# Packed attentions: order of the plain products, the turn of the maxima and the repeats

### What does this kernel compute?

```python
# L1x
logits = jnp.einsum('bhqd,bhkd->bhqk', q, k) * SCALE
masked = jnp.where(mask, logits, -1000000000.0)
weights = jax.nn.softmax(masked, axis=-1)
weights = weights * mask.astype(weights.dtype)
denom = jnp.maximum(weights.sum(axis=-1, keepdims=True), 1e-09)
weights = weights / denom
out = jnp.einsum('bhqk,bhkd->bqhd', weights, v)
# L1f
scores = jnp.einsum('bqhd,bkhd->bhqk', q, k) / math.sqrt(dh)
attn = jax.nn.softmax(scores, axis=-1)
out = jnp.einsum('bhqk,bkhd->bqhd', attn, v)
```

### Which lines change?

On TensorE the second half of a round's plain products (`natural(nr, 1)`) moves from the end of the round to behind `values` and ahead of `turn_max`, of the repeats and of `turn_out`; for the first two items `turn_max` stays ahead of it, and the second half of the last round of the head goes behind the first `scores`. VectorE's order follows: from the third item on three of the four `stat` come before `with_max`, for the first two items one. In L1x the repeat of the queries comes a round later, and of the value products two stand before the first repeat where three stood; the others are spread over the head, and ScalarE's copies of them move along. In L1f the second group's keys are repeated in the round of its queries. GpSimd waits at two places of its splits until a spread of maxima by VectorE is done.

```diff
@@ class Packed
+        self.ahead = 1 if mask else 2
+
+    def repeats_keys(self, g, c):
+        return (c + 1) // (B * self.keys // 512) if g > 1 else 0
@@ pe_packed
+        FILL_BEHIND = {(0, 0): (5, "S3"), (0, 1): (6, "T1"), (1, 0): (7, "T0"), (2, 0): (8, "T1")}
...
-                if nr < a.lead and a.mask and part == 0:
-                    pe_fill_value(pe, 6 + nr, ("S3", "T0", "T1")[nr])
-                elif nr < a.lead:
+                if a.mask and (nr, part) in FILL_BEHIND:
+                    pe_fill_value(pe, *FILL_BEHIND[nr, part])
+                elif nr < a.lead - part:
...
             if a.mask:
-                pe_fill_value(pe, 5, "T1")
-            spare(pe, "S0", 1 if a.mask else 4)
+                pe_fill_value(pe, 4, "T0")
+            else:
+                spare(pe, "S0", 4)
             for r in range(-a.lead, a.rounds + 2):
+                nr, turned = r + a.lead, (r + 1) // rpi if (r + 1) % rpi == 0 else NG * B
...
                 if 0 <= r < a.rounds:
                     scores(r)
-                if r + a.lead < a.rounds:
-                    natural(r + a.lead, 0)
+                if r == 0:
+                    natural(nr - 1, 1)
+                if nr < a.rounds:
+                    natural(nr, 0)
+                if r < -1:
+                    natural(nr, 1)
...
                 if 1 <= r <= a.rounds:
                     values(r - 1)
-                if (r + 1) % rpi == 0 and 0 <= (r + 1) // rpi < NG * B:
-                    turn_max((r + 1) // rpi)
-                g, q = divmod(r + a.lead + 2, B * rpi)
+                if turned <= 1 and r >= -1:
+                    turn_max(turned)
+                if r >= 0 and nr < a.rounds:
+                    natural(nr, 1)
+                if 1 < turned < NG * B:
+                    turn_max(turned)
+                g, q = divmod(r + a.lead + a.ahead, B * rpi)
                 if 1 <= g < NG and q < 2:
...
                     for c in range(halves):
-                        if q == (c + 1) // halves:
+                        if q == a.repeats_keys(g, c):
...
                     turn_out(g - 1)
-                if r + a.lead < a.rounds:
-                    natural(r + a.lead, 1)
@@ pe_l1x
             pe_fill_value(pe, 2, "S3")
-            pe_fill_value(pe, 3, "S0")
-            pe_fill_value(pe, 4, "T0")
+            pe_fill_value(pe, 3, "T1")
@@ act_packed
             if a.mask:
-                act_fill_value(act, 5)
+                for n_ in range(3, 9):
+                    act_fill_value(act, n_)
             for r in range(-a.lead, a.rounds + 2):
-                if a.mask and r < 0:
-                    act_fill_value(act, 6 + r + a.lead)
@@ packed (VectorE)
+                    turned = (r + 1) // rpi if r >= -1 and (r + 1) % rpi == 0 else NG * B
+                    before_max = 1 if turned <= 1 else 3
                     if nr < a.rounds:
-                        stat(nr, 0)
-                        stat(nr, 1)
-                    if (r + 1) % rpi == 0 and 0 <= (r + 1) // rpi < NG * B:
-                        with_max((r + 1) // rpi)
+                        for i in range(before_max):
+                            stat(nr, i)
+                    if turned < NG * B:
+                        with_max(turned)
+                    if nr < a.rounds:
+                        for i in range(before_max, 4):
+                            stat(nr, i)
+                        if (nr + 1) % rpi == 0 and nr // rpi < DVE_SPREADS:
+                            spread(nr // rpi)
...
-                    if nr < a.rounds:
-                        stat(nr, 2)
-                        stat(nr, 3)
-                        if (nr + 1) % rpi == 0 and nr // rpi < DVE_SPREADS:
-                            spread(nr // rpi)
@@ GpSimd, splits of the value products
+                if k in (3, 5):
+                    pool.wait_ge(sem("L1x.m16"), 1 + k // 5)
                 pool.tensor_tensor(VL[:, n // 2, half], V32[k % len(V32)], VH[:, n // 2, half], ALU.subtract)\
                     .then_inc(sem("L2.vsplit"), 1)
```

More of the change, by code:

```diff
@@ L1518, in _ @@
             act_fill_value(act, 2)
-            act_fill_value(act, 3)
-            act_fill_value(act, 4)
             act_packed(act, L1X)
```

### What did one profiled run look like?

The page is one execution under the profiler, slowest core; times in us unless marked ns, Lnnn a source line. Parts: engine busy times, 40 slices in busy tenths (PEclk is TensorE's granted clock), DMA queues, the critical chain, the costliest instruction groups (busy, mean ns, idle before and its releaser), DMA issues.

```text
span 541.1 us, 13280 instructions
## 1 busy us (share of the span) xinstructions
PE 506.2 (94%) x4897; PEld 295.4 (55%) x4905; DVE 434.8 (80%) x1217; ACT 340.5 (63%) x683; POOL 263.3 (49%) x289
## 2 busy tenths in 40 slices
PE   8889999998999799998899899989999999999996
PEld 4355566567853233343334467636666667855584
DVE  7999999998685888736876899888888887698533
ACT  5698888888347366644663777738888888214012
POOL 7957777777734734400132734127767766100100
PEclk9999999999999899999999999999999999999959
DMA  9660000001030000000002021000000011000000
GB/s 231 126 190 15 1 2 3 1 2 42 18 141 0 2 0 2 3 1 0 2 1 79 21 79 58 2 1 2 1 3 1 2 33 49 1 0 2 1 0 21
DMA packets 24083, 15.42 MB, mean 28 GB/s; under 512 B 8083, under 2 KB 22230, under 8 KB 23894
## 3 DMA queue, kind: packets, MB, share of 16 engines
q1 hardware_dynamic: 24022, 14.60, 9.8%
HBM read 14.33 MB, written 0.26 MB: 27 GB/s over the span
## 4 chain that ended last, share of the span: by engine, by line
PE 58%; DVE 17%; issue 16%; ACT 6%; POOL 3%; DVEq 0%; POOLq 0%; ACTq 0%
PE pspair L515 9%; PE psO L530 5%; PE psM L471 5%; PE psS L501 4%; PE psO L729 3%; PE pspair L501 3%; PE pspair L704 3%; PE pspair L1006 2%; ACT PP L1348 2%; PE psS L381 2%; DVE nmx L1835 2%; DVE Zt L1720 2%; PE psS L678 1%; PE psS L978 1%; PE pspair L549 1%
## 5 line engine op out<-in xcount | busy, mean ns | idle before, releaser
L515 PE MATMUL pspair<-ident,PP 128*128 128x128 f32 x512 | 82.2, 283 | 2.0 <-ACT PP L1348 1.7
L515 PEld LDWEIGHTS pspair<-ident,PP 128*128 128x128 f32 x512 | 54.2, 141 | 29.7 <-issue 20.2
L530 PE MATMUL psO<-V,PP 128*128 128x64 f16 x1536 | 65.7, 193 | 2.6 <-DVE Oall L1767 2.0
L530 PEld LDWEIGHTS psO<-V,PP 128*128 128x128 f16 x1536 | 60.0, 98 | 7.8 <-DVE PP L1727 2.9
L1414 ACT ACTIVATE PP<-pspair 128x1024 f32<-128x1024 f32 x48 | 46.5, 1021 | 25.7 <-PE pspair L715 25.5
L1727 DVE TENSOR_TENSOR PP<-pspair,PP 128x512 f16<-128x512 f32 x66 | 45.4, 687 | 17.3 <-ACT PP L1332 17.3
L1348 ACT ACTIVATE PP<-scores_m,nm 128x512 f32<-128x512 f32 x64 | 46.5, 726 | 5.4 <-DVE nm L1711 5.4
L2433 POOL TENSOR_TENSOR PP<-acc,one 128x512 f16<-128x512 f32 x32 | 33.3, 1040 | 33.7 <-ACT acc L1330 33.7
L2422 POOL TENSOR_TENSOR ln_rs<-ln_ve,minus_half 128x4 f32<-128x4 f32 x10 | 10.3, 1032 | 80.6 <-DVE ln_ve L1617 77.4
L2433 POOL TENSOR_TENSOR PP<-y_sb,one 128x512 f16<-128x512 f32 x30 | 31.2, 1040 | 21.2 <-ACT y_sb L1330 21.2
L1332 ACT CAST PP<-pspair 128x512 f16<-128x512 f32 x66 | 38.3, 580 | 0.9 <-PE pspair L515 0.9
(11 more groups left out here) (600 smaller groups left out, 1256.3 us busy)
## 6 DMA issues: line engine op xcount, KB each, us to landing
W<-in_L_ffn_W SPq DMA_DIRECT2D x16, 256.0 KB, 2.9
bigw<-in_L_xattn_w_q SPq DMA_DIRECT2D x2, 512.0 KB, 6.7
bigw<-in_L_xattn_w_kv SPq DMA_DIRECT2D x1, 1024.0 KB, 4.7
V<-in_ctx SPq DMA_DIRECT2D x1, 512.0 KB, 4.4
bigw<-in_L_xattn_w_v SPq DMA_DIRECT2D x1, 512.0 KB, 5.7
mask_b<-in_mask_BxS_ff SPq DMA_DIRECT2D x1, 512.0 KB, 7.3
bigw<-in_L_xattn_w_k SPq DMA_DIRECT2D x1, 512.0 KB, 5.8
bigw<-in_L_xattn_w_o SPq DMA_DIRECT2D x1, 512.0 KB, 4.1
```

What stands on the lines that cost most here:

```text
L515: mm = pe.transpose(bank[f"T{j % 2}"][:, k * P:(k + 1) * P], Pb[j % 4][:, k * P:(k + 1) * P], ident[:])
L530: mm = pe.matmul(bank["O"][:, (j % UPH) * a.dv:(j % UPH + 1) * a.dv], (PTH, PTL)[ppart][j % 4][:, k * P:(k + 1) * P], (VH, VL)[vpart][:, b ...
```

### How fast was the old version?

| | |
|---|---|
| time, median of 3 runs | 537.09 us (537.09 to 538.93) |
| the profiled execution's own time | 543.02 us |
| its span | 541.1 us |
| granted TensorE clock, mean | 0.983 |
| TensorE busy | 506.2 us (94%) |
| VectorE busy | 434.8 us (80%) |
| ScalarE busy | 340.5 us (63%) |
| GpSimd busy | 263.3 us (49%) |

### What happened to the run time?

Slower: a run takes 0.65% more time than it did.

| | before | changed |
|---|---|---|
| median | 538.72 us (42 runs, 535.40 to 544.66) | 541.94 us (42 runs, 540.72 to 552.67) |
| the profiled execution's own time | 543.02 us | 542.99 us |
| its span | 541.1 us | 541.1 us |
| granted TensorE clock, mean | 0.983 | 0.987 |
| L1f, from the first repeat of the queries to the addition of its output | 40.60 us (251.88 to 292.48) | 46.68 us (251.87 to 298.55) |

The changed kernel is slower: the ratio of its time to that of the kernel before is 1.0065, with a 95% interval of 1.0047 to 1.0083, or about 3.5 us (0.0065 x 538.7). The ratio leaves out executions more than 1.5% above the fastest of their kernel, among them four of the changed kernel at 551 us and above. The two profiled executions have the same span and would by themselves say "no change". The rows of the granted clock show why they mislead.

What follows compares the result with a forecast made beforehand. No engine was taken to be at its limit; the order of the in-order engines and the ring of three banks set the pace. 537.1 - 0.2 (L1x) + 1.5 (L1f) = 538.4 us, range 533.5 to 541.5.

Steps and rivals of the forecast that it cites:

- The first repeat in L1x comes earlier by one value product, 0.8 us: Head of L1x: the first repeat comes one value product earlier, an estimated gain of 0.8 us.
- In L1x the turned round hangs on the second maximum, and 0.25 us are saved in three rounds: Turned rounds of L1x: the turn takes the second plain product's bank, mask products follow at once; 0.25 us saved in three rounds.
- The turned output waits for the third maximum, 0.7 us; the repeat of the queries moves into a plain round, 0.6 us: Rounds of L1x: both lengthen two rounds each, by 0.7 us and 0.6 us, together 2.6 us on.
- The other ending: Both attentions: ring waits hide behind ScalarE's exponentials, about 533 us; faster by over 0.5% was given 0.30.
- The first scores of L1x come 4.5 us earlier, and 2.1 us stay: Head of L1x: first scores some 4.5 us earlier; plain products paid in the next two rounds, leaving about 2.1 us.
- The spread no longer runs beside GpSimd's splits, 1.4 us: Head of L1x: VectorE's spread no longer runs beside GpSimd's splits; 1.4 us back for its first instruction and its neighbour.
- L1f's repeats and turned outputs wait, 0.3 us in five rounds, 1.5 us: Rounds of L1f: both wait for the third maximum, some 0.3 us more in five rounds, 1.5 us slower.
- L1f's term of the sum: L1f's share of the forecast time: 1.5 us slower, from repeats and turned outputs waiting for the third maximum.

### Why was the prediction wrong in its size?

The forecast was 538.4 us from 537.1, a loss of 1.3 us (0.24%), most likely within half a per cent. The measured loss is 0.65% (0.47 to 0.83%), about 3.5 us, and the median of 541.94 us lies above the forecast's upper bound of 541.5. Of the 3.5 us between 541.94 and 538.4 us, 1.6 us are the starting point: the forecast started from 537.09 us, the median of three executions, and over 42 the kernel before has 538.72 us. The rest, about 2 us, is loss that the forecast did not have.

**The main cause.** The loss arises in L1f, the attention of 256 keys, and its largest part is a fall of TensorE's clock there. With L1f's order put back alone the kernel took 537.55 us (ratio 0.999 to the kernel before, 0.9943 to 1.0037); with the change in L1f alone it took 542.09 us (four executions). In the profiled executions L1f took 40.6 us before and 46.7 us after. The loss has three parts, by these profiles:

- The fall of TensorE's clock: 3.83 us. After L1f's first scores the plain products pushed behind them leave TensorE waiting for VectorE (pauses of 0.32, 0.95, 0.22 and 0.41 us), and the granted clock is 0.50 for 10 us behind them. With five spare products that fill two of these pauses, those of 0.95 and 0.22 us, the clock stayed at 1.00 and L1f took 42.85 instead of 46.68 us. The whole kernel then took 539.31 instead of 541.94 us, so by the medians the clock is worth 2.6 us. The Trainium skill, page "TensorE: Matmul & The Clock Gate", section "A second HAM failure mode: psum-queue depth-cycling", describes a kernel that cycles PSUM banks and in which "the PE micro-idles between MM groups frequently enough that HAM oscillates" (HAM is its name for the clock gate). The trace agrees in part: pauses of 0.95 us at most stood ahead of the fall, but the clock fell once in L1f and did not oscillate.
- The new order of the steady rounds, with its bank waits: 1.77 us. Repeats and turned outputs now stand behind the turn and take the banks of the third and fourth plain product, so that they wait for those maxima, and the next scores stand behind them. With the new order in L1f only from the round after the first scores on, L1f took 42.37 us at full clock (the kernel 540.08 us); the waits at repeats and turned outputs in it are 0.19 to 0.56 us.
- The head (L1f up to its second scores) at full clock: 0.48 us, the difference of 42.85 and 42.37. The spare products are in the first of these, and what they cost was not separated.

The other way round, with the head new and the steady rounds as before, the clock fell again, behind the same pauses, and L1f took 42.43 us (the kernel 539.91 us).

**Step by step.**

- "The first repeat in L1x comes earlier by one value product, 0.8 us": right. It came at 170.20 instead of 171.36 us, 0.3 us of it the earlier start of this execution.
- "In L1x the turned round hangs on the second maximum, and 0.25 us are saved in three rounds": right in kind. The three rounds are shorter by 0.40, 0.41 and 0.20 us; the first two also lost the repeat of the queries, so only the 0.20 is the turn's alone.
- "The turned output waits for the third maximum, 0.7 us; the repeat of the queries moves into a plain round, 0.6 us": right in kind and nearly in size. Two rounds take 4.15 instead of 3.50 us (+0.65) and two 3.43 instead of 2.96 (+0.47). The other ending, that these waits hide behind ScalarE's exponentials (about 533 us), did not come: the turned output stood idle for 0.40 us and its round grew. Its sum has room for the gain of only four or five of the fourteen turned rounds behind the first scores.
- "The first scores of L1x come 4.5 us earlier, and 2.1 us stay": the first scores came 5.1 us earlier (180.17 for 185.27 us), of which 1.3 us were left at the third scores (190.39 for 191.68), 0.3 us of it the earlier start of this execution. So the head kept about 1.0 us, half of the forecast. The kernel before had its half clock ahead of its first scores, 182 to 185 us; the changed one has it at 183 to 187 us, between its first and second, where it stretches them. The rounds behind the third scores cost 1.3 us where the forecast had 1.85. Counted from its own start L1x is 0.3 us slower, where 0.2 us faster was forecast. That this is so near is luck in part: gain and cost were both put too high, and cancel.
- "The spread no longer runs beside GpSimd's splits, 1.4 us": right. Its two first instructions took 0.48 and 0.18 us instead of 0.84 and 0.98, a gain of 1.2 us. Before, the first ended at 179.50 and the second at 180.52 us, and the GpSimd instructions beside them ended at 179.47 and 180.47 us: these VectorE instructions ended when GpSimd's did. The Trainium skill, page "GPSIMD Engine Reference", section "Key points", says that GpSimd shares its SBUF interfaces with VectorE; the trace agrees: while the split ran, the CAST took 0.98 us, without it 0.18.
- "L1f's repeats and turned outputs wait, 0.3 us in five rounds, 1.5 us": right in kind and near in sum, 1.77 us. Four rounds were longer, by 0.40 to 0.60 us, and two shorter, by 0.08 and 0.22 us.
- What failed is L1f's term of the sum, 1.5 us: it counted the waits of the steady rounds alone. The forecast said nothing of L1f's head, where plain products also move behind the first scores, and nothing of the clock. The head costs 0.48 us at full clock, and 3.83 us more as the profiled execution ran. The forecast counted TensorE's pauses as time waited, but not what the clock does behind them. Measured in the same way, L1f cost 6.1 us and not 1.5.

The sum of the parts in the profile is 6.1 us, more than the 3.5 us of the medians. Against the kernel with L1f's order put back, 537.55 us, the medians give 4.4 us: 1.8 us for head and rounds (539.31) and 2.6 us for the clock (541.94). Most executions of the changed kernel have a mean granted clock of 0.994, 0.991 or 0.987, with times near 540.8, 541.8 and 543.1 us, and the profiled one is of the slowest of these three kinds; with L1f put back most were at 0.997 to 0.994 and 537 to 538 us. So the low stretch in L1f is probably shorter in most executions than in the one profiled, and the clock's part with it. That is argued from mean clocks and was not shown: only single profiles tell where the clock was low. Nor was a kernel tried that both fills the pauses and puts the old rounds back, so that the three parts are read from pairs of runs, not each switched off in one.

### What carries over to other kernels?

When several kinds of fills share a small ring of banks, list for every fill which one stands a ring's length ahead of it after the reorder, and whose read frees it: moving a product ahead of a turn shifts the waits of everything behind. Work that is pushed behind the first result of a stage is not saved; the reader that paces the stage still has to go through it, and the pauses that it leaves on TensorE can cost more by the clock (3.8 us in the profile, 2.6 us by the medians) than by their own length (1.9 us). Compare stages, not spans: two executions of equal span hid a stage that was 6.1 us longer.

### What did the runs show of the hardware?

Pauses of 0.32, 0.95, 0.22 and 0.41 us stood ahead of a fall of the granted clock to 0.50 (1.2 GHz). With five products of 512 columns in the second and third it stayed at 1.00, though the other two pauses remained. The low stretch lasted 10 us in the changed kernel's profile and about 3.6 us in that of the kernel with the old rounds behind the same pauses. The mean clocks of the changed kernel's executions (0.994, 0.991, 0.987) suggest that its length changes from one execution to the next, and what sets it is open. Nor does the same code always bring the fall: in the head of L1x the clock was 0.50 from 182 to 185 us in the profile of the kernel before, and full in the profile of the kernel with the change in L1f alone, whose L1x is the same.

VectorE's small instructions between SBUF operands took 0.84 and 0.98 us beside a GpSimd split, for 0.48 and 0.18 us in the changed kernel, and ended within 0.05 us of the GpSimd instruction beside them. Its 512-column maxima out of PSUM took 0.69 us with and without a split beside them.
